# A conv-attention-spline layer on one core: images placed under two ring buffers, own banks for transposes and v, the first spline tile in halves, and a new order on all engines

**Profiler page.** One profiled execution on the slowest core, in us unless ns is written; L12 is line 12 of the kernel. 1 busy time (PEld: TensorE's weight loads), 2 busy tenths in 40 slices (PEclk: granted clock), 3 DMA queues, 4 the chain that ended last, 5 costly groups with the idle time before them and its releaser, 6 DMA issues.

```text
span 404.9 us, 3415 instructions
## 1 busy us (share of the span) xinstructions
PE 379.0 (94%) x1090; PEld 189.0 (47%) x1090; DVE 338.0 (83%) x470; ACT 311.9 (77%) x390; POOL 15.9 (4%) x21
## 2 busy tenths in 40 slices
PE   3899989969976999999999999999999999999996
PEld 2323545348744444554544455545444444443442
DVE  4798999996989693987796897977797989799992
ACT  1387353464897899899797799978889998999940
POOL 9000100100110000000000000000000000000000
PEclk9999999986988999999999999999999999999999
DMA  8800000000000000000000000000000000000000
GB/s 308 354 0 1 2 0 0 1 2 0 0 2 0 2 0 2 0 0 0 2 0 0 1 26 2 1 0 2 0 0 26 0 1 2 0 0 26 1 1 28
DMA packets 3348, 7.98 MB, mean 20 GB/s; under 512 B 384, under 2 KB 2944, under 8 KB 3072
## 3 DMA queue, kind: packets, MB, share of 16 engines
q1 hardware_dynamic: 2752, 7.08, 4.4%
q10 hardware_dynamic: 576, 0.66, 0.6%
HBM read 6.69 MB, written 1.05 MB: 19 GB/s over the span
## 4 chain that ended last, share of the span: by engine, by line
PE 78%; DVE 16%; issue 2%; DMA 1%; ACT 1%; SPq 0%; DVEq 0%
PE ps L1024 31%; PE ps L1043 31%; DVE arena L1306 6%; PE ps L857 4%; PE ps L334 3%; PE ps L985 2%; DMA x<-in_x 1%; PE ps L973 1%; PE ps L318 1%; PE ps L303 1%; DVE arena L1527 1%; PE ps L848 1%; PE ps L958 1%; DVE arena L1373 1%; DVE arena L1302 1%
## 5 line engine op out<-in xcount | busy, mean ns | idle before, releaser
L1024 PE MATMUL ps<-arena,w 128*128 128x512 f32 x288 | 128.9, 599 | 2.7 <-DVE arena L1535 2.7
L1043 PE MATMUL ps<-arena,w 128*128 128x512 f32 x288 | 124.6, 593 | 0.8 <-DVE x L1459 0.8
L1527 DVE TENSOR_TENSOR arena<-arena 128x2048 f32<-128x2048 f32 x40 | 91.1, 2300 | 25.0 <-ACT arena L543 24.9
L543 ACT ACTIVATE arena<-arena,kn 128x2048 f32<-128x2048 f32 x40 | 78.5, 1993 | 11.0 <-DVE arena L1522 9.0
L1043 PEld LDWEIGHTS ps<-arena,w 128*128 128x128 f32 x288 | 54.5, 190 | 69.1 <-issue 64.8
L1024 PEld LDWEIGHTS ps<-arena,w 128*128 128x128 f32 x288 | 54.4, 192 | 65.4 <-issue 65.0
L1535 DVE SCALAR_TENSOR_TENSOR arena<-arena 128x1024 f32<-128x1024 f32 x40 | 47.7, 1221 | 3.3 <-PE ps L1024 2.8
L1547 DVE SCALAR_TENSOR_TENSOR arena<-arena,vecs 128x512 f32<-128x512 f32 x64 | 44.7, 745 | 1.4 <-PE ps L1024 0.8
L1306 DVE SCALAR_TENSOR_TENSOR arena<-arena,vecs 128x528 f32<-128x528 f32 x64 | 45.6, 779 | 0.0
L520 ACT ACTIVATE arena<-arena,neg_knots 128x512 f32<-128x512 f32 x64 | 40.8, 709 | 1.6 <-DVE arena L1522 1.3
L533 ACT ACTIVATE arena<-arena,kn 128x2048 f32<-128x2048 f32 x20 | 40.0, 2000 | 2.0 <-DVE arena L1527 1.6
(11 more groups left out here) (154 smaller groups left out, 334.1 us busy)
## 6 DMA issues: line engine op xcount, KB each, us to landing
w<-in_w SPq DMA_DIRECT2D x2, 2304.0 KB, 13.3
x<-in_x SPq DMA_DIRECT2D x4, 256.0 KB, 5.0
out<-x SPq DMA_DIRECT2D x4, 256.0 KB, 2.2
arena<-in_wa ACTq DMA_DIRECT2D x1, 288.0 KB, 4.1
arena<-in_wb SPq DMA_DIRECT2D x2, 128.0 KB, 5.5
consts<-in_consts ACTq DMA_DIRECT2D x1, 192.0 KB, 3.0
arena<-in_consts ACTq DMA_DIRECT2D x1, 136.0 KB, 5.5
vecs<-in_vecs ACTq DMA_DIRECT2D x1, 28.0 KB, 4.6
```

The lines of the kernel that those rows point to most:

```text
L543: nc.scalar.activation(powers[:, j, :], clamps[:, j, :], ACT.Square, scale=kn[:, 9:10]).then_inc(s_sqr, 1)
L1024: ins = nc.tensor.matmul(ps[:, HIDDEN_BANKS[m % 2], :], w1[:, k, m * P:(m + 1) * P], operand(n, k), start=(i == 0), stop=(i == SLOTS - 1))
L1043: ins = nc.tensor.matmul(ps[:, OUT, :], w2[:, m, k, :], operand(n, k), start=(m == 0 and i == 0), stop=(m == MT - 1 and i == SLOTS - 1))
L1527: nc.vector.tensor_tensor(powers[:, j, :], powers[:, j, :], clamps[:, j, :], ALU.mult).then_inc(s_cube, 1)
```

**Old kernel.**

| | us |
|---|---|
| median of 3 runs | 407.01 |
| lowest and highest | 406.88, 408.67 |
| the profiled execution, its own time | 406.66 |
| its span | 404.9 |

**Reference program.**

```
bases = ((x >= grid[:-1]) & (x < grid[1:])).astype(x.dtype)
...
base + einsum('nig,oig->no', bases, w_spline)
```

**Change tried.**

- **Addresses.** The padded images of q and k, with their sums, are cut into two halves of two chunks. Chunks 0 and 1 of q and k lie under ring buffer 0, with the gate's hidden features; the images of v and the diagonals under buffer 1; chunks 2 and 3 of q and k under buffer 2, with two sums that are used in turn. The convolved v is four pieces of its own. Tile 0 now waits for the taps and norms of chunks 0 and 1, tile 1 for v, tile 2 for all taps, norms and transposes.
- **Banks.** The second attention of all chunks uses banks 2, 3 and 4. Transposes and scores of chunk 0 and the convolution of v use 5 to 7. So `spread_transposes` and `centre` of a chunk wait for the chunk before.
- **Buffers.** The comparisons have one buffer, not two; the squares of `norms` are written onto image rows.
- **Halves.** `centre_distances`, `near_clamp`, `far_clamp`, `squares` and `cubes` of tile 0 are each done in two halves (of 1024 columns). Squares and cubes count on two semaphores, one for each of 0 and 1, so these can come in either order. `distances`, `norms` and `ranks` can be called in parts.
- **Order.** New on all three engines; 16 calls of `touched`. `V_LATE`, `NEAR` and `late_v` have no effect as set.

```
-        img = take(3, IMG_LEN)
-        acc = take(2, ACC_ROWS, IMG)
+        images = [take(2, HALF_LEN)]
+        hid = take(T)
+        assert used[0] <= SLOTS * CH
+        at(SLOTS * CH)
+        images_v = [take(1, HALF_LEN + (CHUNK_ROWS * ROW if V_LATE else 0))]
+        if not V_LATE:
+            images_v.append(take(1, HALF_LEN))
         diag = take(9, P)
...
+        at(2 * SLOTS * CH)
+        images.append(take(2, HALF_LEN))
+        acc = [take(2, CHUNK_ROWS, IMG) for u in range(2)]
...
-        squares_out = take(2, T)
...
-        v = take(T)
+        v = [take(CHUNK_ROWS * IMG) for c in range(NC - 1 if V_LATE else NC)]
...
-        cmp = take(2 * BC, HD * HD)
+        cmp = take(BC, HD * HD)
...
             elif n == 0:
+                eng.wait_ge(s_taps, 18 * NC // 2)
+                eng.wait_ge(s_sq, B)
+                eng.wait_ge(s_z, NC)
+            elif n == 1:
+                eng.wait_ge(s_vps, len(VCONV))
+            else:
                 eng.wait_ge(s_taps, 18 * NC)
-            else:
-                eng.wait_ge(s_vps, NC)
+                eng.wait_ge(s_sq, 2 * B)
                 eng.wait_ge(s_tps, B)
...
-        VCONV = (5, 6, 7, 5)
-        ATTENTION = ((2, 3, 4), (5, 6, 7), (2, 3, 4), (2, 3, 4))
+        VCONV = (5, 6, 5, 7)
+        ATTENTION = ((2, 3, 4),) * NC
         HIDDEN_BANKS, OUT = (5, 6), 7
+        TRANSPOSED = ((7, 5), (0, 1), (0, 1), (0, 1))
+        SCORES = (7, 0, 0, 0)
...
-            nc.gpsimd.memset(img[:, :, :], 0.0).then_inc(s_set, 1)
+            for a in images + images_v[0:1]:
+                nc.gpsimd.memset(a, 0.0).then_inc(s_set, 1)
+            nc.gpsimd.memset(images_v[1], 0.0).then_inc(s_set, 1)
...
-            act.wait_ge(s_set, 1)
+            act.wait_ge(s_set, 4)
...
-                        nc.scalar.activation(squares_out[:, t, b * N:(b + 1) * N], batch_rows(t, b), ACT.Square,
-                                             accum_out=norm[:, t, b:b + 1]).then_inc(s_sq, 1)
+                for i in range(begin, end):
+                    b, t = c * BC + i // 2, i % 2
+                    nc.scalar.activation(junk(t, b), batch_rows(t, b), ACT.Square, accum_out=norm[:, t, b:b + 1]).then_inc(s_sq, 1)
...
-                def squares(n, j):
+                def squares(n, j, h=None):
...
+                        act.wait_ge(s_near if j == 1 else s_far, upto(n, h))
+                        nc.scalar.activation(powers[:, j, part(h)], clamps[:, j, part(h)], ACT.Square, scale=kn[:, 9:10])\
+                            .then_inc(s_sqr[j], weight(h))
...
             def spread_transposes(c):
...
-                elif c == 1:
-                    pe.wait_ge(s_v, NC)
                 else:
-                    pe.wait_ge(s_sv, 1 if c == 2 else 3)
+                    pe.wait_ge(s_sv, c)
...
             def centre(j, c):
...
-                    elif c == 1:
-                        pe.wait_ge(s_v, 2)
                     else:
-                        pe.wait_ge(s_ln[1]["centred"], 1 if c == 2 else 3)
+                        pe.wait_ge(s_ln[1]["centred"], c)
...
             def compare(c):
...
-                if c >= 2:
-                    after(f"ranks{c - 2}")
+                if c >= 1:
+                    after(f"ranks{c - 1}")
...
-                def cubes(n, j):
+                def cubes(n, j, h=None):
                     if even:
-                        dve.wait_ge(s_sqr, 2 * n + j + 1)
+                        dve.wait_ge(s_sqr[j], upto(n, h))
...
                 def pairs(n, h):
                     if even:
+                        for j in range(2):
+                            dve.wait_ge(s_cube[j], 2 * n + h + 1 if n in SPLIT else 2 * n + 2)
```

More of the change, by code:

```diff
@@ L1079, in _ @@
             spread_transposes(0)
-            v_taps(2, 2, 4)
+            project(3, 0)
             attended(0)
+            v_taps(2, 1, 2)
             transposes(1, 0)
+            centre(0, 0)
             transposes(1, 1)
-            centre(0, 0)
-            v_taps(2, 4, 5)
-            scores(1)
-            variance(0, 0)
-            v_taps(2, 5, 7)
-            broadcast(0, 0)
-            v_taps(2, 7, 9)
-            query(0)
-            value(0)
-            v_taps(3, 0, 9)
-            key(0)
@@ L1095, in _ @@
-            spread_transposes(1)
+            variance(0, 0)
+            v_taps(2, 2, 3)
+            scores(1)
+            broadcast(0, 0)
+            v_taps(2, 3, 4)
+            query(0)
+            key(0)
+            v_taps(2, 4, 5)
             scores1(0, 0)
             scores1(0, 1)
+            v_taps(2, 5, 6)
+            value(0)
+            v_taps(2, 6, 8)
+            key_sums(0)
+            v_taps(2, 8, 9)
+            key_scales(0)
+            v_taps(3, 0, 2)
+            spread_transposes(1)
@@ L1098, in _ @@
+            transposes(2, 0)
+            centre(1, 0)
             attended(1)
+            variance(1, 0)
+            transposes(2, 1)
+            broadcast(1, 0)
             centre(0, 1)
-            key_sums(0)
+            scores(2)
             variance(0, 1)
-            key_scales(0)
+            v_taps(3, 2, 3)
             broadcast(0, 1)
-            transposes(2, 0)
+            v_taps(3, 3, 4)
             query(1)
             key(1)
-            centre(1, 0)
-            transposes(2, 1)
@@ L1109, in _ @@
-            variance(1, 0)
+            value(1)
+            v_taps(3, 4, 5)
             scores1(1, 0)
             scores1(1, 1)
-            scores(2)
-            broadcast(1, 0)
-            transposes(3, 0)
-            transposes(3, 1)
+            v_taps(3, 5, 8)
             key_sums(1)
-            value(1)
+            v_taps(3, 8, 9)
             key_scales(1)
-            scores(3)
+            hidden(0, 0, 0, 1)
             spread_transposes(2)
+            hidden(0, 0, 1, 2)
             attended(2)
@@ L1590, in spline_steps @@
-                row_factor(3)
-                far_clamp(1)
+                x1(2)
+                conv(3, 3, 6)
+                far_clamp(1)
+                conv(3, 6, 9)
+                cubes(1, 1)
+                inverse(0, 2)
                 cubes(1, 0)
-                cubes(1, 1)
                 pairs(1, 0)
                 pairs(1, 1)
+                keep(0, 2)
                 uppers(1, 0)
                 uppers(1, 1)
+                norm_inverse(3)
+                fold(2)
+                scale_k(3, 0)
@@ L1612, in spline_steps @@
[L1612 to L1614 removed]
+                far_clamp(4)
+                spread_heads(3)
                 pairs(3, 0)
+                scaled_output(2)
                 pairs(3, 1)
+                row_factor(3)
+                result(2)
                 uppers(3, 0)
[L1618 to L1619 removed]
+                cubes(4, 0)
+                fold(3)
+                cubes(4, 1)
                 uppers(3, 1)
@@ L1806, in _ @@
             temper(0)
+            keep_limit()
+            compare(0)
             shift(0)
-            compare(0)
             conv(1, 8, 9)
-            conv(2, 0, 1)
-            ranks(0)
-            choose(0)
-            row_factor(0)
-            spread_heads(0)
-            conv(2, 1, 2)
+            ranks(0, 0)
+            ranks(0, 1)
+            ranks(0, 2)
+            choose(0)
+            spread_heads(0)
+            row_factor(0)
+            conv(2, 0, 1)
             norm_inverse(1)
```

1020 lines of the change are left out of this document (562 added, 458 removed).

**Forecast.** VectorE was taken to bound the front up to the first spline matmul, TensorE the rear. Start 105.2 plus rear 283.1 gave a span of 388.3; with 1.76 added, 390.1 us, own range 383 to 397 (384 to 399 stated).

**Outcome.** The edit saved 4.8% of the run time.

The changed kernel takes 388.37 us (387.18 to 388.65, 4 runs), the one before, measured beside it, 407.56: a ratio of 0.952, with an interval of 0.949 to 0.955. The forecast was 390.1. The profiled execution spans 386.6 us.

The account below looks back on a forecast made before the run.

Parts of the forecast that it names:

- The front as VectorE's: Ahead of the first spline matmul VectorE sets the length; moving 19.1 us net of its work behind shortens the whole.
- My sum: First spline matmul's start: 126.57 less 19.1 of moved VectorE work and (9.3 - 7) of waits, 105.2 us (98.2 to 112.2).
- The halves: Tile 0: one of four half cubes leaves VectorE's front, 1.25 us, against three added instructions, 0.5 us.
- The folds: fold(2) and fold(3) move behind tile 0's first pairs: 2.5 us off VectorE's front.
- The waits: VectorE's front waits fall from 9.3 to 7 us (range 0 to 14), with five of 21 ScalarE table loads gone.
- the 1.6 us at the start: First six spline matmuls: 4.22 us at granted clock 0.50 would become 2.6, so 1.6 off the rear.
- The rear: From the first spline matmul on, TensorE sets the length: 278.3 us plus 6.4 moved, less 1.6, is 283.1.
- The lead of the last tile: At the end, the last tile's first pair precedes TensorE's coming by about 2 us; it should come out alike.
- the first rival: ScalarE and VectorE together bound the rear, so moved work comes back: 394.2 us, or 404.4; chance 0.15.
- One bank set: Second rival, at centre(0, 1): shared banks 2 to 4 make chunks follow each other; start 125, total 409.9 us; chance 0.06.
- My rival: The second rival: centre(0, 1) waits for keep(1, 0), ending at 98 us, to empty its bank; 409.9 us; chance 0.06.
- The last step of the sum: From span to time: 1.76 us added to 388.3 gives 390.1; the profiled execution stood 0.35 under the median.

Follow-up runs that it names:

- experiments 1, 2 and 5: Changed kernel with conv(3)'s taps back ahead of tile 0 (398.79 us); tile 0 in one piece (392.86); VectorE's front waits filled (386.45, with two more taps 387.58).
- experiment 7: Changed kernel with clamp repeats as load: tile 3 on ScalarE 393.50 us, on VectorE 392.52; on ScalarE, tile 16 389.07, tile 13 390.11.

**Why the forecast held, and which steps did not.**

- **The front as VectorE's.** Shown for its end, where the moved work stood: 9.7 us of taps cost 10.4, and the rear did not change. But I took the front as one stretch. In its first 40 us TensorE has no gap, and filling VectorE's waits there gave nothing. My sum gave a start of 105.2; it was 103.65. Of the 1.55, VectorE's busy time fell by 20.3 where I had 19.1, and the waits came out at 6.6 for my 7.
- **The halves.** The step that was mis-sized most. I counted one half cube of 1.25 against three instructions of 0.16, VectorE's work alone. Undone, it costs 4.5 in the medians, 2 to 3 where the clock held: the half squares let ScalarE copy chunk 1's key in time for TensorE.
- **The folds.** 2.5 in my sum, 2.5 to 3.0 where the clock fell least, 6 where it fell more.
- **The waits.** I took 2.3 us off and named table loads. The loads did fall to 16, but what they gave was not tried by itself. The run with idle matmuls shows another source of the same size, 2.3 us: TensorE at 0.50 behind its wait at centre(0, 1). In my sum the clock had only the 1.6 us at the start. So this term was right in size, with a cause at least partly other than the one named: in part that is luck.
- **The parts do not add up to the whole.** 10.4, 4.5 and 4.4 undone one at a time and 2.3 for the clock are 21.6, more than the 19.2 measured, with others of the moved parts not tried alone. Each part undone alone also brings TensorE idle time and costs clock. So the total came out although one of its terms was far too small; which of the others were too large, or overlap, is not shown.
- **The rear.** 282.95 for 283.1, so what moved is sized rightly in sum, and the start is at full clock (1.10 us for its first two matmuls). It comes back as 282.96 to 283.01 in the runs of experiments 1, 2 and 5, whatever they did to the front. The reason I gave for its holding was wrong. I compared idle sums: 8.9 us of ScalarE's work into 14. The changed kernel still has 79.92 - 72.21 = 7.7 idle us on ScalarE up to the first output matmul, and 6.1 us of load there cost 5.1 (5.9 in the rear of the profile). It holds because the order puts each moved step where nobody in TensorE's queue waits for it.
- **The lead of the last tile.** Its size came out (2 us), but it is not the mark of an exhausted pair that I took it for in the first rival (experiment 7).
- **One bank set.** The start was 103.65, not 125, and centre(0, 1) waited 0.20 us for x1(1), keep(1, 0) being done: I had this keep at 89, it came at 83.49. Between x1(0) and it VectorE has 25.57 us of work, where the old 37.97 less the 6.8 and 1.3 that I took off leave 29.9, and its waits there are 0.5 us, from 3.9. By the rule of the Trainium skill, page "Perfetto Trace Analysis", section "Optimizing Tensor Performance", that groups should rotate through banks, the sum would have been 409.9; here the trace shows no wait for the bank. Nor could it have decided at this place: on VectorE's list keep(1, 0) stands ahead of x1(1), for which centre(0, 1) waits too, so its own input always comes after the bank is empty (84.92 and 84.15 us here). My rival did not look at this order.
- **The last step of the sum.** I named 0.35 us between the profiled execution and the median and did not add it. With it the forecast is 390.4, which changes nothing here.

**What to carry to other kernels.**

Where another engine sets a stretch and TensorE is nearly full in it, a late microsecond costs itself, and here some 1 to 3 us more where the wait brought TensorE's clock down: keep work in TensorE's queue where it waits. Idle sums say little of what a stretch can take in; look instead for the steps that have no lead in the queue of the engine that sets the end, and at what stands ahead of them on the others.
